# Transposes two turns ahead, into two pairs of PSUM banks, in the output stage of a graph network kernel

### What does this kernel compute?

```python
ft = accum * norm                     # scattered sums of the edges
ft = ft + w_bias + x @ w_loop
mu = jnp.mean(ft, axis=0)
var = jnp.mean((ft - mu) ** 2, axis=0)
ft = bn_gamma * (ft - mu) / jnp.sqrt(var + EPS) + bn_beta
...
x = _layernorm(x + relu(ft), axis=-1)
```

### What was edited?

TensorE transposes the rows of turn t+2 ahead of the matmuls of turn t, where it was turn t+1. `ps_t` has two pairs of banks, chosen by the turn's slot, and the transposes of a turn wait for the copy of two turns before. To make room in PSUM, `ps_a`, which is used once before the turns begin, lies in a part of `ps_u`. TensorE writes out its last five turns rather than the last one, since those two turns ahead of the end differ.

```diff
-def in_turns(eng, body, peeled=1):
+def in_turns(eng, body, peeled=1, tail=0):
...
-    with eng.Fori(peeled, NG // UNROLL) as i:
+    with eng.Fori(peeled, NG // UNROLL - tail) as i:
         for k in range(UNROLL):
             body(Turn(i, k))
-    body(Turn(NG // UNROLL, 0))
+    for g in range(NG - 1 - tail * UNROLL, NG):
+        body(Turn(g // UNROLL, g % UNROLL))
...
-        ps_t = ps("ps_t", [P, 2, G * P])
+        ps_t = ps("ps_t", [P, 2, 2, G * P])
         ps_u = ps("ps_u", [P, 2, CH, D])
-        ps_a = ps("ps_a", [P, 512])
+        ps_a = ps_u[:, 1, 0, :]
...
                 for h in range(2):
-                    pe.wait_ge(turned_sb[h], t.g)
+                    if not (t.starts and t.k < 2):
+                        pe.wait_ge(turned_sb[h], t.g - 1)
                     for j in range(G):
-                        last = nc.tensor.transpose(ps_t[:, h, j * P:(j + 1) * P], x1[:, s4, h * G + j, :], ident[:, :])
+                        last = nc.tensor.transpose(ps_t[:, s, h, j * P:(j + 1) * P], x1[:, s4, h * G + j, :], ident[:, :])
                     last.then_inc(turned[h], 1)
 
             def body(t):
                 s, u = t.slot(), t.uses()
-                if t.next():
-                    turn_rows(t.next())
+                if t.next() and t.next().next():
+                    turn_rows(t.next().next())
...
             turn_rows(Turn(0, 0))
+            turn_rows(Turn(0, 1))
             pe.wait_ge(s_ready, 1)
-            in_turns(pe, body)
+            in_turns(pe, body, tail=1)
...
-                    nc.scalar.activation(x1_t[:, s, h * G * P:(h + 1) * G * P], ps_t[:, h, :], ACT.Copy)\
+                    nc.scalar.activation(x1_t[:, s, h * G * P:(h + 1) * G * P], ps_t[:, s, h, :], ACT.Copy)\
```

### Where does the old version spend its time?

One profiled execution on the slowest core, in us unless ns is written; L12 is line 12 of the kernel. 1 busy time (PEld: TensorE's weight loads), 2 busy tenths in 40 slices (PEclk: granted clock), 3 DMA queues, 4 the chain that ended last, 5 costly groups with the idle time before them and its releaser, 6 DMA issues. The chain is left out here.

```text
span 1882.1 us, 25669 instructions
## 1 busy us (share of the span) xinstructions
PE 1365.9 (73%) x6353; PEld 976.6 (52%) x6353; DVE 1340.8 (71%) x5582; ACT 841.5 (45%) x2251; POOL 1112.8 (59%) x1198
## 2 busy tenths in 40 slices
PE   0767576767775526544299999999999957888873
PEld 0444354545554425444166666666666645666662
DVE  6466767666766787653278788787878857888884
ACT  2455555545564214432033333333333314777774
POOL 3777565656564677655644666666667534444550
PEclk9877666667766655555599999999999977787785
DMA  3556554555453539972234444444444416777872
GB/s 121 195 186 204 175 191 159 194 167 186 167 190 123 151 119 317 318 238 99 67 80 119 130 127 127 127 121 127 122 128 131 120 69 234 267 262 262 262 260 88
DMA packets 215594, 316.54 MB, mean 168 GB/s; under 512 B 27002, under 2 KB 131782, under 8 KB 215472
## 3 DMA queue, kind: packets, MB, share of 16 engines
q1 hardware_dynamic: 169496, 207.29, 34.8%
q0 software_dynamic: 31488, 56.69, 11.3%
q10 hardware_dynamic: 14488, 51.22, 6.8%
HBM read 168.82 MB, written 154.13 MB: 172 GB/s over the span
## 5 line engine op out<-in xcount | busy, mean ns | idle before, releaser
L654 POOL DMA_INDIRECT gathered_f<-in_x,gather_idx x392 | 377.4, 963 | 224.1 <-issue 183.0
L1375 PE MATMUL ps_p_g<-bases_sb_g,gathered_t_g 128*128 128x512 f32 x784 | 373.8, 597 | 1.7 <-DVE odd_g L1604 1.3
L1604 DVE SCALAR_TENSOR_TENSOR even_g<-ps_p_g,coef,even_g 128x128 f32<-128x128 f32 x588 | 202.8, 345 | 106.0 <-ACT odd_g L1456 105.6
L1288 POOL DMA_INDIRECT delta_table<-rows,scatter_idx x197 | 198.3, 1007 | 121.6 <-DVE rows L1599 67.5
L1303 POOL DMA_INDIRECT gathered_g<-x_table,gather_idx x196 | 188.3, 961 | 118.4 <-PE ps_t_g L1358 60.4
L663 POOL DMA_INDIRECT x_table<-rows,scatter_idx x197 | 202.2, 1026 | 77.2 <-issue 64.6
L1981 POOL TENSOR_TENSOR rows<-rows,a_all_o 128x256 f32<-128x256 f32 x196 | 142.2, 757 | 178.2 <-DMA rows<-delta_table 154.8
L1455 ACT ACTIVATE even_g<-ps_p_g,coef 128x128 f32<-128x128 f32 x196 | 72.0, 367 | 322.4 <-PE ps_p_g L1375 301.2
L1604 DVE SCALAR_TENSOR_TENSOR odd_g<-ps_p_g,coef,odd_g 128x128 f32<-128x128 f32 x588 | 201.1, 342 | 0.0
L1375 PEld LDWEIGHTS ps_p_g<-bases_sb_g,gathered_t_g 128*128 128x128 f32 x784 | 133.1, 191 | 99.7 <-issue 86.6
L1379 PEld LDWEIGHTS ps_g_g<-xg_g 128*128 128x128 f32 (+1 forms) x784 | 118.4, 191 | 94.3 <-issue 93.7
(11 more groups left out here) (351 smaller groups left out, 2930.1 us busy)
## 6 DMA issues: line engine op xcount, KB each, us to landing
sums_table<-rows SPq DMA_DIRECT2D x98, 256.0 KB, 4.7
xin_f<-in_x SPq DMA_DIRECT2D x48, 512.0 KB, 3.9
x_table<-xin_f ACTq DMA_DIRECT2D x48, 512.0 KB
delta_table<-rows SPq DMA_DIRECT2D x48, 512.0 KB
xg_g<-x_table SPq DMA_DIRECT2D x48, 512.0 KB, 5.2
rows<-x_table SPq DMA_DIRECT2D x48, 512.0 KB, 4.2
rows<-delta_table SPq DMA_DIRECT2D x48, 512.0 KB, 6.1
out<-rows ACTq DMA_DIRECT2D x48, 512.0 KB, 6.6
```

Source lines behind the costliest of these rows:

```text
L654: nc.gpsimd.indirect_dma_start(out=ends[:, s, e, j, :], out_offset=None, in_=m["x"][:, :], in_offset=bass.IndirectOffsetOnAxis(ap=gather_i ...
L1288: nc.gpsimd.indirect_dma_start(out=m["delta_table"][:, :], out_offset=bass.IndirectOffsetOnAxis(ap=scatter_idx[:, col:col + 1], axis=0), i ...
L1375: mm(ps_p[:, j % 2, half, :, :], ends_t[:, i % 2, j * P:(j + 1) * P], bases_sb[:, half * 512:(half + 1) * 512], start=True, stop=True).the ...
L1604: return stt(out, ps_p[:, j % 2, b // 4, b % 4, :], coef[:, t, b:b + 1], out, ALU.mult, ALU.add)
```

### How long did it take before?

| what | before |
|---|---|
| median of three runs | 1881.91 us |
| the profiled execution: its own time | 1883.84 us |
| the profiled execution: its span | 1882.1 us |
| PE busy over the span | 1365.9 us (73%) |
| DVE busy over the span | 1340.8 us (71%) |
| ACT busy over the span | 841.5 us (45%) |
| POOL busy over the span | 1112.8 us (59%) |
| moved over HBM | 172 GB/s over the span |

### Faster or slower?

Change in run time: +2.8%.

| what | before | after |
|---|---|---|
| median of four runs | 1881.7 us | 1935.3 us (1929.36 to 1936.43) |
| ratio, 95% interval | | 1.0284 (1.0249 to 1.0318) |
| profiled execution: time, span | 1883.84, 1882.1 us | 1936.4, 1934.7 us |
| first to last start of VectorE's first addition (49 turns) | 1568.3 to 1858.4: 290.1 us | 1573.0 to 1910.9: 337.9 us |
| a turn (that, over 48) | 6.04 us | 7.04 us |

The kernel is slower by 54 us. Of the 52.6 us between the two spans 47.8 lie between the first and the last turn of the output stage, and 4.7 ahead of the first (1573.0 against 1568.3 us).

The account below looks back on a forecast made before the run. It took the output stage to be bound by a new two-turn ring through the x load: 13.3 to 14.2 us against 12.3, 24 times, 24 to 46 us. Taking 22 us gave 1904 us, between 1880 and 1930.

Parts of the forecast that it names:

- That the change removes little: Output stage: ACT need not wait for transposes, but hardly waits now, 2.5 us in all; copy, transposes, matmuls stay chained.
- The new ring over two turns: Output stage: x load issue 0.2, landing 4.2, transposes 1.4, matmuls 4.4, DVE 2.9 to 3.8, hand-overs 0.2 us.
- The prediction's sum: Output stage: load issue through DVE and hand-overs, 13.3 to 14.2 us for two turns, a loss of 24 to 46 us.
- The baseline: Output stage before the change: two turns take 12.3 us, from 41 turns in 250 us.
- The step that failed: Output stage: loss taken a little below 24 us, at 22 us, because loads should land sooner when the stage runs slower.
- TensorE's term: Output stage, two-turn sum: transposes 1.4 us (8 x 0.17) and matmuls 4.4 us (16 x 0.19, 2 x 0.465, gaps).
- The range: Whole kernel: forecast time between 1880 and 1930 us, around 1904 us.
- The strongest way to no loss: Output stage: PE keeps full clock, transposes 1.04 and matmuls 2.9 us; 11.4 us hides below 12.3, kernel 1880 us.

### Why was the prediction right in its mechanism and wrong in its size?

The prediction was 1904 us, in a range from 1880 to 1930; the kernel took 1935.3 us, a loss of 54 us where 22 were forecast. The direction and the mechanism were right, the size was not.

**The main cause.** TensorE runs in order. The transposes of turn t+2 stand ahead of the matmuls of turn t, and the x rows of turn t+2 are loaded into a slot that VectorE frees after turn t-2. TensorE waited on this load 84.2 us in all, where it had been 7.6 us. With this wait alone put into the kernel before, and nothing of the PSUM change, the kernel took 1929.7 us against 1880.7: 49 of the 54 us.

**That the change removes little.** Right. The prediction had it that ScalarE waits only 2.5 us for transposes (from 1610 to 1860 us; over all turns it was 12.8) and that the transposes still need the pair of banks that turn t's copy frees. With two turns of distance and eight x slots, where the rows were there in time, the 49 turns took 292.1 us against 290.1 before, with 53.8 us of waits for the copy (48.5 before). What two pairs of banks do allow is to take the transposes out from behind the copy: with one turn of distance the turns took 282.7 us and the kernel 1876.7 us, and with the transposes moved behind the matmuls 279.0 and 1873.4 us.

**The new ring over two turns: issue, landing, transposes, matmuls, VectorE.** Right. It stands in the chain of the kernel after (the work that ended last, followed back from wait to wait) and took 14.30 us from the load issued at 1680.28 to the next at 1694.58 us; the mean of two turns was 2 x 337.9 / 48 = 14.08 us. The prediction's sum was 13.3 to 14.2 us.

**The baseline.** The prediction set this against 12.3 us, from 41 turns in 250 us, which give 12.2; the two turns before took 2 x 290.1 / 48 = 12.09 us. The loss comes out 0.2 us short by this, 24 times, 5 us.

**The step that failed.** The sum gave a loss of 24 to 46 us. The prediction then took "a little less than the low end, because loads should land sooner when the stage runs slower", 22 us. Over all turns the loads did land sooner, 3.6 us at the median of the stage against 4.2. But the chain is made of the ring's own landings, and those were no shorter than the sum's 4.2: the 18 that lie on it between 1600 and 1880 us took 74.9 us, 4.2 each. Most took 3.2 to 3.7 us, five took 4.9 to 6.8. One of the long ones came while the delta load of the turn before was still on its way: that was issued at 1743.74 and GpSimd began on it at 1749.63, and the x load was issued at 1748.59 (chain of the kernel after, start and duration).

```profile
1737.65 3.38 DMA rows<-x_table
...
1741.16 1.09 PE ps_t_o L1832 x8
...
1745.16 0.21 DVE rows L1939
...
1748.59 6.45 DMA rows<-x_table
...
1762.15 4.11 DMA rows<-x_table
```

**TensorE's term was too small as well.** The sum had 5.8 us (1.4 for the transposes and 4.4 for the matmuls), from means over all turns. In the ring from 1680.28 it took 7.07 us (1683.87 to 1690.94), with eight transposes in 1.96 us where the high clock gives 1.09; over the 18 transposes on the chain the time from their start to VectorE's first addition was 6.3 us in the mean. The kernel before already had such a turn on its chain: copy done at 1696.77, transposes from 1696.81, VectorE at 1703.74, 6.9 us. The turns with transposes above 1.5 us rose from 15 to 23 of the 45 that start after 1575 us, and the mean granted clock fell from 0.80 to 0.76. The Trainium skill, page "TensorE: Matmul & The Clock Gate", section "What's actually happening", says that a hardware block sets the clock by how busy TensorE has been recently. The trace agrees for this pair of kernels, with 190 us busy of 250 at 0.76 against 202 of 250 at 0.80; busy time over a long stretch does not order all of them, since the kernel with the transposes behind the matmuls had 196 us at 0.82.

**The range.** Its upper end, 1930 us, lies just above 1882 plus the sum's high end of 24 x 1.9 = 46 us. With the right baseline that end would have been 24 x (14.2 - 12.1) = 50 us; measured between the first and the last turn were 47.8. Another 4.7 us lie ahead of the first turn, where the prediction had nothing. Of these 3.0 are in the earlier stages, which the change doesn't touch (TensorE's first matmul of L1747 starts at 1547.29, of L1748 after at 1550.33), and 1.7 come between that and VectorE's first addition, where the transposes of a third turn (1.94 us) now stand ahead of the first matmuls of the turns.

**The strongest way to no loss** was that TensorE keeps its full clock, so that the ring takes 11.4 us and hides. One ring did: from 1737.65 to 1748.59 us it took 10.94 us, with 4.00 us from transposes to VectorE. But only 5 of the 18 transposes on the chain took 1.09 us, and 12 took 1.96 or 1.97. As an estimate, with a landing of 4.2, TensorE's term at 4.0 every time, the 3.7 us that passed in the mean from VectorE's first addition to the next load, and 0.1 between landing and transposes, the ring would take 12.0 us, and no loss would be left against 12.09; no run held the clock steady to show it.

### What carries over to other kernels?

An engine that works in order pays for looking ahead with every wait that stands in front of work already ready. Before the distance is raised, follow the operand back to what frees its slot: if the slots were sized for the old distance, the new distance closes a ring through the load, and its sum, taken with the waiting turns' own durations and set against the measured period, is the price. Where a second buffer is added, ask which wait it removes at the old distance too: here the second pair of banks with transposes one turn ahead gave 4 us, and with transposes two turns ahead but behind the matmuls 7 us, where the full change lost 54.

### What did the runs show of the hardware?

In the kernel after, a late landing often cost TensorE more than the wait itself: the same eight transposes took 1.09 us without a wait and 1.97 us behind one of 3.44 us, and the matmuls behind them 2.08 against 1.16 us. It did not always show at once: behind a wait of 3.27 us, at 1856.84 us, the transposes took 1.09 us, and only the matmuls behind them were slow (seven in 1.86 us). The landing of one 512 KB load in the kernel after ranged from 3.2 to 9.4 us at a median of 3.7. In the kernel with the transposes behind the matmuls, whose DMA traffic was denser (259 against 228 GB/s from 1600 to 1850 us), the median of the stage was 4.9 against 3.6 us, and it was still the faster kernel, since its waits for loads stood behind the matmuls of the turn and not in front of them.
